# Constant products on TensorE between the attention and the experts: ten ahead of the tokens' product, four and two ahead of the first blocks' transposes

**Profile.** The page is one execution under the profiler, slowest core; times in us unless marked ns, Lnnn a source line. Parts: engine busy times, 40 slices in busy tenths (PEclk is TensorE's granted clock), DMA queues, the critical chain, the costliest instruction groups (busy, mean ns, idle before and its releaser), DMA issues.

```text
span 372.6 us, 9667 instructions
## 1 busy us (share of the span) xinstructions
PE 340.5 (91%) x3302; PEld 301.3 (81%) x3302; DVE 280.1 (75%) x570; ACT 208.1 (56%) x502; POOL 110.6 (30%) x192
## 2 busy tenths in 40 slices
PE   4979989999999999999975899999999999999991
PEld 2657677888888888888853799999999999999991
DVE  1866679998998999888997347356877877878860
ACT  1481366777666666666662253354755656656540
POOL 5542522222222222231003302404324325234221
PEclk9999999999999999999996699999999999999998
DMA  7471079910000000000006577847556557463000
GB/s 190 148 244 45 22 229 350 341 57 26 25 23 24 25 25 25 25 25 27 27 28 256 186 289 270 289 142 257 187 162 249 202 183 266 158 235 110 29 2 0
DMA packets 24349, 50.33 MB, mean 135 GB/s; under 512 B 2130, under 2 KB 14587, under 8 KB 24195
## 3 DMA queue, kind: packets, MB, share of 16 engines
q1 hardware_dynamic: 20699, 41.56, 33.4%
q0 software_dynamic: 2816, 7.64, 6.2%
q10 hardware_dynamic: 808, 0.79, 0.7%
HBM read 43.78 MB, written 6.62 MB: 135 GB/s over the span
## 4 chain that ended last, share of the span: by engine, by line
PE 75%; DVE 7%; ACT 5%; DMA 5%; issue 4%; POOL 1%; DVEq 1%; POOLq 0%; ACTq 0%
PE bank L1077 16%; PE bank L1089 11%; PE bank L895 7%; PE bank L967 6%; DMA rows_room<-token_rows,from_row 5%; PE bank L1102 5%; PE bank L990 4%; PE bank L1041 4%; PE bank L834 4%; PE bank L901 3%; PE bank L1048 3%; PE bank L1006 3%; ACT experts L635 3%; PE bank L815 2%; ACT w_ring L726 2%
## 5 line engine op out<-in xcount | busy, mean ns | idle before, releaser
L1077 PE MATMUL bank<-blkT,w_ring 128*128 128x128 f32 x704 | 84.8, 280 | 0.0
L1077 PEld LDWEIGHTS bank<-blkT,w_ring 128*128 128x128 f32 x704 | 83.3, 197 | 0.2
L782 ACT ACTIVATE rows_room<-bank,b1T 128x128 f32<-128x128 f32 x176 | 49.7, 366 | 28.9 <-PE bank L1077 28.9
L772 ACT ACTIVATE w_up<-experts 128x1024 fp32r x34 | 34.1, 1050 | 36.7 <-PE bank L1089 33.4
L732 ACT ACTIVATE w_ring<-w_ring 114x456 f32<-114x456 f32 x64 | 36.3, 582 | 27.7 <-DVE w_ring L1462 27.6
L565 POOL DMA_INDIRECT rows_room<-token_rows,from_row x22 | 22.9, 1042 | 77.8 <-DVE blk_out L1612 71.7
L1455 DVE TENSOR_REDUCE smax<-bank 114x4 f32<-114x456 f32 x64 | 38.7, 626 | 4.1 <-PE bank L990 3.5
L507 POOL TENSOR_TENSOR rs<-mv,eps 114x1 f32<-114x1 f32 (+1 forms) x31 | 5.9, 190 | 115.1 <-DVE mv L1538 96.3
L1599 DVE TENSOR_TENSOR w_low<-experts,w_up 128x1024 fp32r<-128x1024 f32 x34 | 40.0, 1218 | 0.0
L1089 PE MATMUL bank<-w_up,act_up 128*128 128x256 f32 x136 | 39.9, 293 | 0.0
L573 POOL DMA_INDIRECT out_dram<-blk_out,to_row x22 | 28.8, 1311 | 37.1 <-DVE blk_out L1612 31.9
(11 more groups left out here) (179 smaller groups left out, 625.2 us busy)
## 6 DMA issues: line engine op xcount, KB each, us to landing
w_ring<-in_L_ffn_w_dram SPq DMA_DIRECT2D x22, 1024.0 KB, 5.0
experts<-in_L_ffn_w_dram SPq DMA_DIRECT2D x8, 1024.0 KB, 12.0
token_rows<-work SPq DMA_DIRECT2D x16, 228.0 KB
experts<-in_x_dram SPq DMA_DIRECT2D x3, 576.0 KB, 6.8
rows_room<-in_txt_dram SPq DMA_DIRECT2D x1, 1232.0 KB
attn_w<-in_L_ffn_b_dram SPq DMA_DIRECT2D x1, 1024.0 KB, 8.7
experts<-in_L_tok_W_proj_dram ACTq DMA_DIRECT2D x2, 384.0 KB, 5.7
experts<-in_L_attn_w_attn_dram SPq DMA_DIRECT2D x1, 768.0 KB, 4.5
```

What stands on the lines that cost most here:

```text
L772: act.activation(w2_up[:, part, :], w2_sb[:, bass.ds(e, 1), part, :], ACT.Copy)\
L782: ins = act.activation(actT[:, par, c, :], bank[2 * par + c // 4][:, c % 4 * 128:(c % 4 + 1) * 128], ACT.Gelu, bias=b1T[:, bass.ds(e * FC ...
L1077: ins = pe.matmul(bank[2 * par + n][:, j * 128:(j + 1) * 128], w1_now[:, slot, c, f * 128:(f + 1) * 128], blkT[:, par, c, :], start=(c == ...
```

**Timings so far.**

| what | value |
|---|---|
| median of three runs | 374.13 us |
| the profiled execution's own time | 374.77 us |
| its span in the trace | 372.6 us |
| TensorE products (PE), busy | 340.5 us, 91% |
| TensorE weight loads (PEld), busy | 301.3 us, 81% |
| VectorE (DVE), busy | 280.1 us, 75% |
| ScalarE (ACT), busy | 208.1 us, 56% |
| GpSimd (POOL), busy | 110.6 us, 30% |

**Task.**

```python
h = tok(x, ...)                               # patches, layer norm, projection, layer norm
h = concatenate([h, txt], axis=1)             # (16, 114, 256)
h = h + attn(layernorm(h), w_attn, w_proj)
z = layernorm(h).reshape(-1, 256)
probs = softmax(z @ gate_w)
e_of = argmax(probs, -1)
for e in range(8):
    y = gelu(z @ w1[e] + b1[e]) @ w2[e] + b2[e]
    out += where(e_of == e, probs[e], 0)[:, None] * y
h = h + out
```

**Change tried.** The helper takes the PSUM bank to write to. Ten constant products into bank 0 (A) are issued in the last step of attention, ahead of the wait for the tags and of `tell`; four ahead of `block_T(0)`, and two ahead of `block_T(1)`. The wait for ScalarE's two copies out of bank 0 (`ranks_kept`) moves from ahead of `block_T(0)` to ahead of the ten.

```diff
-            def keep_awake(times):
+            def keep_awake(times, idle=bank[6]):
 
                 for n in range(times):
-                    pe.matmul(bank[6][0:T, 0:HG * T], ident_bf[:, :], mask_bf[:, :, :].rearrange("p h t -> p (h t)"),
+                    pe.matmul(idle[0:T, 0:HG * T], ident_bf[:, :], mask_bf[:, :, :].rearrange("p h t -> p (h t)"),
                               start=True, stop=True)
...
                     pe.wait_ge(v_copied, f + 1)
                     if n is None:
+                        pe.wait_ge(ranks_kept, 2)
+                        keep_awake(10, A)
                         pe.wait_ge(tokens_tagged, 1)
                         tell(V[:, 0:2 * EARLY], tagged1, FIRST, 0, 2).then_inc(tokens_ps, 1)
...
-            pe.wait_ge(ranks_kept, 2)
+            keep_awake(4, A)
             block_T(0, 0)
+            keep_awake(2, A)
             block_T(1, 1)
             hidden(0, 0)
```

**Effect.** Run time went down by 0.74%.

The changed kernel takes 371.34 us (median of 15 runs, 370.44 to 373.71), the kernel before 374.18 us (15 runs beside them, 373.07 to 375.5). The ratio is 0.9926, 95% interval 0.991 to 0.9942: 0.74% faster, about 2.8 us. The profiled execution of the change took 371.99 us, its span is 369.8 us.

A forecast was written before the change was run, and what follows sets the result against it. TensorE sets the end from 214 us; before it, waits for tags and gather lower its clock. 374.13 - 2.34 (hidden products) + 0.3 (lateness) gives about 372.1 us, range 371.1 to 373.8 with 8 chances in 10.

The forecast's parts named there:

- The path: From 214 us on TensorE is busy almost without a gap, so the first expert block's gain should be kept.
- The low clock's price: First expert block's 32 hidden products: 6.07 us at the lower clock against 3.73 us later, 2.34 us lost.
- The ten's lateness: Ten products before the tokens' product: 3.2 us from about 196.5 us, late by some tenths, 0.3 us lost.
- The step that failed: Last image's products, at the low clock, get faster but off the path, hidden by the gather; no gain counted.
- The clock in the gaps that stay: Clock may fall again in the last image's 1.58 us reciprocal wait or the rest of the gather's wait.
- the case that the forecast had priced: Clock falls again in a remaining gap, half of the hidden products run at the low clock: 373.2 us.

The follow-up runs named there:

- thin products: The changed kernel with its sixteen constant products 8 columns wide instead of 456, in the same places: 373.63 us beside 374.76 for the kernel before, ratio 0.9991.

**Why the prediction was right, and where it was not.**

**The main cause.** The gain of 2.8 us (371.34 us against 374.18, ratio 0.9926) comes mainly from TensorE's clock. The constant products fill waits in which the clock used to fall or stay at its lower level (0.50 of full, 1.2 GHz), and the first expert block's 32 hidden products run at the full 2.4 GHz: 3.74, 3.78 and 3.74 us in three traces, against 6.07, 5.04 and 6.42 us in three of the kernel before, 2.1 us less on average. Sixteen products of 8 columns in place of 456, in the same places, gave 373.63 us against 374.76 for the kernel before, ratio 0.9991 (0.997 to 1.0012), no gain clear of noise, and hidden products of 4.67 us; so the gain comes from the wide products and not from the edit around them.

**The path.** The forecast said that what the first block gains is kept to the end, since TensorE is busy from there on. That held. With eleven constant products put behind the fast hidden products, 2.12 us more at the full clock, the time was 374.29 us, ratio 0.9995 (0.9966 to 1.0025): the whole gain was gone. One to one would be about 373.5 us, which the interval includes; the trace of that kernel waited 1.44 us for a later gather besides, so the loss is not shown to be the 2.12 us alone.

**The low clock's price**, forecast as 6.07 - 3.73 = 2.34 us: 2.33 us in the first pair of traces. It was one execution's figure. In the three traces of the kernel before the clock comes back 2.7 to 5.6 us after the hidden products have begun, and the price goes with it: 5.04 - 3.75 = 1.3 us in one trace, 6.42 - 3.75 = 2.7 in another.

**The ten's lateness**, forecast as 0.3 us net with 0.32 us a product from about 196.5 us on: gross too small. TensorE still had to wait for ScalarE's copy ahead of them and issued them at 197.62 us. The clock had fallen by then, so in the change's first trace they took (201.43 - 197.62) / 10 = 0.38 us each, from start to start, and the tokens' product came 201.64 - 200.10 = 1.54 us after the tags (0.75 us in another trace), where it had been 0.15. The price of 0.32 was read near the kernel's start and is neither level's: eleven at the full clock took 2.12 us, 0.19 each. The Trainium skill, "TensorE: Matmul & The Clock Gate", section "Back-to-back issue gap", gives N/1.2 ns at the low and N/2.4 + 2.5 ns at the full clock as the gap from one product of N columns to the next, weight loads aside; for 456 columns that is an estimate of 380 and 193 ns, and the traces' 0.38 and 0.19 us agree. But most of the lateness was given back: the first gather took 4.25 us and not 4.76, and from the start of its transposes to the hidden products it took 209.29 - 207.83 = 1.46 us, not 208.64 - 206.71 = 1.93, at the full clock. From the last image's first transposed probabilities to the hidden products it was 16.51 us in this trace and 16.26 in the first of the kernel before, 0.25 us lost, close to the forecast's 0.3; but on average of three traces each it was 16.3 us with the change and 16.35 us without it. A net loss of nothing to 0.25 us out of a gross one of 0.6 to 1.4 was not what the forecast had worked out: that its 0.3 came close is luck. Where lateness is not given back it is paid: twenty products in place of ten gave 373.66 us where the change beside it gave 371.56 (their intervals overlap), and the hidden products began 18.9 us after that point.

**The step that failed** was that the last image's products get faster "off the path: the gather hides them". In two of three traces of the kernel before, and in one of three of the change, the chain that ended last ran through them: VectorE had first to finish the last image's residual, weights and tags, and copied the first block only after that. In one trace of the kernel before the block's transposes were done at 207.97 us and the copy began at 208.44. The gather and the last image end within about half a microsecond of each other, so neither alone is the path, and the ten, which bring the clock back for the last image, can earn there too; how much they do was not measured apart.

**The clock in the gaps that stay.** The forecast feared that it would fall again while TensorE waits for VectorE's reciprocal. It did not: with 0.93 us idle there, the clock of the change stayed at 1.00. Nor did it fall in what the four left of the wait for the gather, 0.45 us idle in one trace and 0.89 in another, again at 1.00. It does fall when the wait for the gather is left empty: with the ten alone it fell at about 207.2 us, the hidden products took 5.15 us, and the kernel 372.86 us, ratio 0.9965. That is close to the case that the forecast had priced, half of the hidden products at the low clock (at 373.2; its own terms give 374.13 - 1.17 + 0.3, about 373.3). With the four and the two alone it was 372.5 us, ratio 0.9941, hidden products 3.81 us. So by the medians the products in the gather's wait carry most of the gain; what the ten add to them is within the intervals.

**What was not foreseen, and stays open.** Averages of three traces each: up to the first block's second matrix the change gains 26.84 - 24.68 = 2.2 us; from there to the last product 146.1 - 144.6 = 1.5 us; ahead of the place of the change it loses 0.5 us, where no line differs. In that part the clock fell at 24 to 28 us in all three traces of the change and in one of three of the kernel before. Of the 1.5 us, 1.1 come in two block steps that wait for later blocks' gathers, at about 257 and 271 us in the first trace: they take 7.23 and 7.20 us on average in the kernel before, 6.66 and 6.67 in the change. TensorE is idle for 0.2 to 0.5 us each there in the three traces of the kernel before, and has no such wait between 230 and 275 us in the three of the change. The code is the same there, the first of the two gathers is issued at the same distance (33.40 us) from the first block's second matrix in the first pair, and the low clock does not explain it: the kernel with eleven products put back, at the full clock, waited 1.44 us for one such gather, and the kernel with the ten alone, whose hidden products were slow, for none. Whether these waits belong to the kernels or to chance is not settled; so neither is where the 0.8 us come from by which the measured 371.3 lies below the forecast 372.1.

**What to carry to other kernels.**

Where a burst of work on TensorE's path follows short waits, read the granted clock at its start before anything else: where it began at 0.50 the same products took 5.04 to 6.42 us instead of 3.73, and a few wide products without use in the wait ahead of it can buy that back. Fill the wait that ends just before the burst first; price the filler at the low clock (here 0.38 us each, not 0.19), since whatever runs on after the awaited event delays what hangs on it. Check by putting the won time back at another place: if the end does not follow, the gain came from elsewhere.

**What the runs showed of the hardware that was not expected.**

- Nearly the same work got the clock back at quite different times. In the first trace of the kernel before the hidden products began at 208.43 us and the clock came back at about 213.3 (mean 0.84 from 213 to 214); with thin products they began at 208.32 and it was back at about 210.3 (mean 0.86 from 210 to 211). The last image's products show it too: from the tokens' product on, which began at 199.80, 199.22 and 200.22 us in the three traces of the kernel before, the clock was back at about 203.1 us (mean 0.94 from 203.0 to 203.6) and 203.4 (mean 0.79 from 203 to 204) in two, while in the third TensorE was busy for 6.6 of the 7 us from 200 to 207 us at 0.50 throughout, and the clock came back only at about 215.1 (mean 0.97 from 215 to 216). A single trace prices the low clock to no better than about a microsecond.
- The clock fell about 0.9 us after TensorE had become idle at 205.6 us (mean 0.90 from 205.6 to 206.7, so 0.22 us of it at 0.50), in a wait of only 1.13 us, after a stretch that was busy in part. The Trainium skill, "TensorE: Matmul & The Clock Gate", section "HAM oscillation — how this bites in real kernels", tells of longer waits for DMA after which each burst starts at the low clock. The trace agrees on the effect, and shows it for a shorter wait.
- At 24 to 28 us, in code that all the kernels share, the clock fell in some executions and not in others (0.65 from 24 to 26 us in the first trace of the change, 1.00 in the first of before, 0.50 in its third), and in the first pair what followed was about half a microsecond later.
- In the kernel before the first gather was issued at 201.86 us and took 4.76 us, beside a weight load that was issued at 197.6 us and landed after 7.4 us. In two traces of the change it took 4.63 us where it was issued at 202.78, and 4.25 us where it was issued at 203.54, when the load, issued at 198.1, had landed after 5.0 us. So here a gather issued later was not later by as much.
